# Leaving out five single zero matmuls behind the scores of the second batch

**Trace summary.** The page is one execution under the profiler, slowest core; times in us unless marked ns, Lnnn a source line. Parts: engine busy times, 40 slices in busy tenths (PEclk is TensorE's granted clock), DMA queues, the critical chain, the costliest instruction groups (busy, mean ns, idle before and its releaser), DMA issues.

```text
span 120.8 us, 2342 instructions; the slowest of 8 cores (118.9 to 120.8 us)
## 1 busy us (share of the span) xinstructions
PE 112.8 (93%) x760; PEld 88.0 (73%) x760; DVE 93.2 (77%) x248; ACT 76.3 (63%) x163; POOL 72.2 (60%) x79
## 2 busy tenths in 40 slices
PE   6799999999989999899999999999999999999930
PEld 2385966759768989588687788888888877888920
DVE  0026499997858899999699988789995877977781
ACT  2426669967977865495789766776575867362101
POOL 8452656949024529428489977798895596414040
PEclk9999999999999999999999999999999999999996
DMA  3893524000500001424344269557466642400002
GB/s 83 163 237 75 180 58 144 0 0 10 188 8 0 0 0 27 173 44 173 45 175 102 93 137 295 206 176 262 155 126 204 251 166 94 150 32 0 0 0 87
DMA packets 9276, 13.05 MB, mean 108 GB/s; under 512 B 808, under 2 KB 6832, under 8 KB 9264
## 3 DMA queue, kind: packets, MB, share of 16 engines
q1 hardware_dynamic: 8832, 12.49, 34.0%
q10 hardware_dynamic: 432, 0.41, 1.8%
HBM read 12.50 MB, written 0.39 MB: 107 GB/s over the span
## 4 chain that ended last, share of the span: by engine, by line
PE 71%; DVE 12%; issue 5%; POOL 5%; DMA 4%; ACT 1%; POOLq 1%; SPq 0%; ACTq 0%
PE bank L1093 66%; DMA xin<-in_x 4%; POOL Pe L345 3%; DVE negm L680 2%; DVE Pe L864 2%; PE bank L1292 2%; DVE PT L864 1%; PE bank L1139 1%; DVE wscaled L811 1%; POOL wl L324 1%; PE bank L1195 1%; DVE ca L846 1%; POOLq L110 1%; POOL rstd L362 1%; POOL yrs L420 1%
## 5 line engine op out<-in xcount | busy, mean ns | idle before, releaser
L324 POOL TENSOR_TENSOR wl<-wraw,wh 128x384 fp32r<-128x384 f32 x33 | 34.6, 1062 | 12.5 <-ACT wh L435 12.4
L526 ACT ACTIVATE SG<-bank 128x512 f32<-128x512 f32 (+1 forms) x39 | 20.7, 532 | 15.9 <-PE bank L1093 14.8
L1093 PE MATMUL bank<-x1Th,wh 128*128 128x512 f32 (+1 forms) x78 | 28.8, 369 | 0.4 <-issue 0.2
L1093 PE MATMUL bank<-x1Th,wl 128*128 128x512 f32 (+1 forms) x78 | 28.1, 360 | 0.0
L1093 PE MATMUL bank<-x1Tl,wh 128*128 128x512 f32 (+1 forms) x78 | 28.0, 359 | 0.0
L331 POOL TENSOR_TENSOR hl<-PT,hh 128x512 fp32r<-128x512 f32 x15 | 20.3, 1353 | 8.7 <-ACT hh L533 8.6
L1093 PEld LDWEIGHTS bank<-x1Th,wh 128*128 128x128 f32 x78 | 14.7, 188 | 3.4 <-DVE PT L864 0.6
L1093 PEld LDWEIGHTS bank<-x1Th,wl 128*128 128x128 f32 x78 | 14.6, 188 | 2.5
L435 ACT ACTIVATE wh<-wraw 128x384 fp32r<-128x384 f32 x33 | 16.3, 516 | 0.0
L1093 PEld LDWEIGHTS bank<-x1Tl,wh 128*128 128x128 f32 x78 | 14.7, 188 | 2.2
L864 DVE TENSOR_TENSOR bank<-SG,bank 128x512 f32<-128x512 f32 x13 | 9.0, 695 | 4.8 <-PE bank L1093 4.0
(11 more groups left out here) (159 smaller groups left out, 198.5 us busy)
## 6 DMA issues: line engine op xcount, KB each, us to landing
wraw<-in_wexp SPq DMA_DIRECT2D x11, 576.0 KB, 4.1
spare<-shares SPq DMA_DIRECT2D x11, 256.0 KB, 3.3
QM<-shares SPq DMA_DIRECT2D x8, 256.0 KB, 4.0
xin<-in_x SPq DMA_DIRECT2D x2, 128.0 KB, 3.8
out<-xin SPq DMA_DIRECT2D x2, 128.0 KB, 1.9
wts<-in_wsmall SPq DMA_DIRECT2D x1, 224.0 KB, 8.9
wts<-in_wsmall ACTq DMA_DIRECT2D x1, 192.0 KB, 5.9
wts<-in_wsmall ACTq DMA_DIRECT2D x1, 131.0 KB, 4.4
```

Source lines behind the costliest of these rows:

```text
L324: pool.tensor_tensor(wl[:, n % WRING], wraw[:, n // CHUNK % 2, n % CHUNK], wh[:, n % WRING].bitcast(f32), ALU.subtract).then_inc(wl_s, 1)
L526: act.activation(SG[:, i % 2, toks], G_bk[i % 2][:, toks], ACT.Silu).then_inc(sg_s, 1)
L1093: return pe.matmul(o, a, b_, start=first, stop=last)
```

**Timings so far.**

| What | Value |
|---|---|
| time, median of 2 runs | 122.62 us (122.34 to 122.91) |
| time of the profiled execution | 122.62 us |
| its span, slowest core | 120.8 us (cores 118.9 to 120.8) |
| granted TensorE clock, mean of each core | 0.992 to 0.997 of full speed |
| TensorE busy (PE) | 112.8 us, 93% |
| VectorE busy (DVE) | 93.2 us, 77% |
| ScalarE busy (ACT) | 76.3 us, 63% |
| GpSimd busy (POOL) | 72.2 us, 60% |
| chain that ended last | PE 71%, DVE 12%, issue 5%, POOL 5%, DMA 4% |

**Task.**

```python
# x: (16, 256, 128) fp32; 16 heads of 8; window of 16 to either side
def attn(x):
    # token 0 of each sequence: full attention with its own weights ("cls")
    global_out = softmax(q0 * scale @ k.T) @ v @ out_w_cls.T + out_b_cls
    # tokens 1..255: attention in a window of 33 keys
    scores = jnp.where(valid, einsum('bqhd,bqwhd->bhqw', Q * scale, Kw), -1e30)
    local_out = softmax(scores) @ Vw @ out_w_loc.T + out_b_loc
    return concatenate([global_out, local_out], axis=1)

def ffn(x):
    # 64 experts of width 64, each token weighs its top 8, and a shared expert
    for e in range(64):
        y += w_dense[:, e] * ((silu(x @ We_gate[e]) * (x @ We_up[e])) @ We_down[e])
    return y + (silu(x @ Ws_gate) * (x @ Ws_up)) @ Ws_down

x = layernorm(x + attn(x))
x = layernorm(x + ffn(x))
```

**Modification.** The five calls of `fill(1)` behind the second batch's scores go, and with them the function. It also held the wait for `k_sb`, which TensorE has already made for the same value in `score_quad(1)`. Nothing else differs.

```diff
@@ -1310,12 +1310,6 @@
                 for n in range(count):
                     mm(S_bk[0][:], cold[:, 0:P], cold[:], True, True)
 
-            def fill(count):
-
-                pe.wait_ge(k_sb, BATCH)
-                for n in range(count):
-                    mm(bkM[:], cold[:, 0:P], cold[:], True, True)
-
             pe.wait_ge(warm, 1)
             keep_warm(WARM_UP)
             pe.wait_ge(ld_id, 16)
@@ -1347,15 +1341,10 @@
             score_quad(1)
             turn(0)
             shift(2, 0)
-            fill(1)
             turn(1)
             shift(2, 1)
-            fill(1)
             shift(3, 0)
-            fill(1)
             cls_turn()
-            fill(1)
-            fill(1)
             context(0)
             shift(3, 1)
             cls_mean()
```

**Predicted.** From 22 to 36 us no engine alone sets the pace; VectorE's smaller wait bounds the gain at 0.7 us, about 0.6 after new waits. 122.6 - 0.6 = 122.0 us, range 120.9 to 123.4.

**Outcome.** The kernel now needs 0.78% less time.

| | before | changed |
|---|---|---|
| time, median | 122.72 us (10 runs) | 121.80 us (11 runs) |
| ratio to before | 1 | 0.9922, 95% interval 0.9898 to 0.9947 |

By the ratio that is 0.96 us less (0.65 to 1.25 by the interval), or 0.8%.

A forecast was written before the change was run, and what follows sets the result against it.

The forecast's parts named there:

- the zero matmuls cost by holding back what stands behind them in TensorE's order: Second batch's attention: four of the five zero matmuls delay the transposes of ca and context(0); 1.0 us on TensorE.
- the first zero matmul: In a gap where TensorE waits for the copies of the first transposes; leaving it out gives nothing.
- TensorE's gain of 1.0 us: Without four zero matmuls, transposes of ca start at about 24.5 us instead of 25.04, context(0) at about 24.8 instead of 25.84.
- the smaller wait: VectorE's 0.73 us idle for the product cls_context gives, against ScalarE's 0.93 for context(0); bounds the gain at 0.7 us.
- new small waits: Waits expected to appear after the change, lowering the gain from 0.7 us at most to about 0.6.
- The strongest way to a slower kernel: Clock falls to half for roughly 8 us until the experts start, adding some 4 us: 126.5 us; held unlikely.
- what the stage gains should reach the end: Expert part behind the second batch's attention keeps TensorE nearly full, so the stage's gain or loss should show in the total.

**Why the prediction was right, and which term was too small.**

- **What costs.** The prediction said that the zero matmuls cost by holding back what stands behind them in TensorE's order, and that this is the cause of any gain. That is the main cause, shown: counted from one fixed VectorE instruction, the reciprocal of `csum`, which the change cannot move, the product with the values that follows them (`context(0)`) started 0.99 us earlier and the first x1 transposes 0.81 us earlier. The measured time fell by 0.96 us (0.65 to 1.25). With ten zero matmuls in place of five the same points came 0.87 us later than before and the kernel took 1.0094 times the time of before (1.0056 to 1.0133). With two in front of `context(0)` it starts 0.80 us behind the transposes of ca, with four 1.23 us, so each further one costs 0.215 us, at a granted clock of 1.00, the 2.4 GHz level. The Trainium skill, "TensorE: Matmul & The Clock Gate", section "Back-to-back issue gap", gives for a matmul by itself columns over 2.4 plus 2.5 ns, about 216 ns for 512 columns, and for a sustained stream of weight loads and matmuls about 131 ns; the 215 ns here agree with the first and not with the second.
- **The first one is free.** The prediction said that the first zero matmul stood in a gap in which TensorE waited for ScalarE's copies. With two in that gap and none elsewhere, `context(0)`, the VectorE product `cmm` and the x1 transposes lay within 0.02 us of the changed kernel's, and the time was 0.9932 of before (0.9902 to 0.9963). The gain came from the other four.
- **TensorE's gain of 1.0 us.** The estimate was 24.5 us for the transposes of ca and 24.8 for `context(0)` on the clock of the profile before, 1.14 and 1.44 us behind the fixed instruction. They came at 1.23 and 1.49. The changed kernel's profile puts the wait ahead of the transposes down to ca, but ca did not hold them: with ca ready 0.57 us sooner (GpSimd's work moved) they started at 1.23 all the same.
- **VectorE bounds it.** The prediction took the smaller wait, VectorE's 0.73 us for TensorE before `cmm` (its part of the global token's product), as the bound. After the change that wait was gone and VectorE went into `cmm` straight from the instruction ahead, 0.81 us sooner. The mechanism is shown from both sides: with one zero matmul put back in front of `context(0)` TensorE was 0.32 us late and `cmm` only 0.14; with VectorE relieved of 0.57 us, `cmm` came 0.16 us sooner with TensorE unchanged.
- **The mis-sized term.** The forecast bound was 0.7 us "at most, about 0.6 after new small waits". The gain in the stage was 0.81 us. The bound was 0.08 us short, since `cmm` may start while the `CT` instruction ahead of it is still ending (27.05 against 26.83 + 0.31 = 27.14 us), and the 0.1 us for new waits should not have been taken off: behind `cmm` both kernels took 5.43 us to the x1 transposes. The forecast gain of 0.6 us lies just under the measured 0.65 to 1.25; the forecast time of 122.0 us against 121.80 is within the range.
- **The clock did not fall.** The strongest way to a slower kernel was that the clock drops without the matmuls, for which the prediction had 126.5 us (its terms, 122.6 and 4, add up to 126.6). The granted clock read 1.00 in every stretch from 20 to 34 us. TensorE was nearly as busy as before, since the real matmuls closed up: 11.15 of the 12 us from 1 us ahead of the fixed instruction, against 11.53 before.
- **What reached the end.** The prediction held that what the stage gains should reach the end, since the experts keep TensorE nearly full. On half of the cores of the changed kernel it did: from the x1 transposes to the end they took the 85.7 to 85.9 us of most cores before. On the others up to 1.0 us was lost again, where ScalarE waited for a late transfer of expert weights (1.04 us on the slowest core); one core of the kernel before has the same wait (0.55 us). Why the transfer is late, and whether the change makes it more frequent, stays open: the prediction had no term for it.
- **What the time of the slowest core adds.** A second measurement of the changed kernel, of four runs, gave 1.56 us less than before (1.01 to 2.10), more than the stage's 0.81. In the two profiles the slowest cores differ by 1.5 us: the one of the kernel before began the stage 1.69 us later; the changed one was 0.81 us quicker through the stage and then took 1.00 us longer in the last part. So it owes something to luck that the first measurement, 0.96 us, comes so near the stage's 0.81 us; the 0.81 us are what the change is shown to give.

**What to carry to other kernels.**

A filler matmul is free only where its engine would have waited anyway: look at what stands behind it in program order and whether that is ready, by the rows that write its inputs. Then follow the released work to the next engine that waits for it: the smaller of the waits came close to the gain here (0.73 us, for a gain of 0.81), and what keeps the next engine busy up to that point shows where more could be had. To read fractions of a microsecond, count from an instruction that the change cannot move, core by core; the time of the slowest core could not tell the kernel with two zero matmuls in the gap (0.9932, 0.9902 to 0.9963) from the one with two in the way (0.9954, 0.9915 to 0.9992).

**What the runs showed of the hardware.**

- **VectorE held by GpSimd.** The scaling of ca (64 x 256, fp32, in SBUF, by a value per partition) takes 0.34 to 0.35 us alone and 0.91 to 0.92 while GpSimd subtracts weights. It then ends about 0.15 us behind GpSimd's instruction, also on cores where GpSimd was later and it took up to 1.20 us: in the changed kernel at 21.85 + 0.92 = 22.77 us, GpSimd's pair at 20.67 + 1.95 = 22.62.

```profile
20.67 1.95 POOL L324 TENSOR_TENSOR wl<-wraw,wh 128x384 fp32r<-128x384 f32 x2
```

  With GpSimd's second subtraction moved away ca was short on every core. The Trainium skill, "SBUF — State Buffer", section "Who interferes with whom", says that `tensor_scalar` can run in a mode of VectorE that takes the port pair it shares with GpSimd, and that the one which issues first has the pair for its whole instruction while the other is fully blocked and not slowed. The ends in these rows agree with a block; that this instruction ran in that mode no run shows by itself.
- **The first zero matmul costs more than the next.** In front of `context(0)` one cost 0.32 us, two 0.54 and four 0.97 (1.81 and 2.03 us less 1.49, counted from the fixed VectorE instruction; 1.23 less 0.26, counted from the transposes of ca). The 0.1 us more of the first is not explained by a run here.
